# Four rotated token chunks in the prologue, and the first maximum pass, the parameter loads and the first weight loads in its block

**Profiler page.** The page is one execution under the profiler, slowest core; times in us unless marked ns, Lnnn a source line. Parts: engine busy times, 40 slices in busy tenths (PEclk is TensorE's granted clock), DMA queues, the critical chain, the costliest instruction groups (busy, mean ns, idle before and its releaser), DMA issues. The chain is left out here.

```text
span 523.7 us, 14172 instructions; the slowest of 8 cores (521.7 to 523.9 us)
## 1 busy us (share of the span) xinstructions
PE 476.3 (91%) x5058; PEld 352.7 (67%) x5058; DVE 434.1 (83%) x911; ACT 439.1 (84%) x900; POOL 265.3 (51%) x240
## 2 busy tenths in 40 slices
PE   0798999999889999999989789999999999999983
PEld 0454445445467878888868568787787888788762
DVE  5559899994788899999969799999999998999652
ACT  3842899997689998999969989899899999988763
POOL 6041003103578655756743787647656776657500
PEclk9997899999899999999999999999999999999998
DMA  6069801100044222322630144504424321432210
GB/s 150 1 145 194 291 13 42 53 31 2 1 121 109 67 75 77 90 74 81 193 98 1 47 117 117 171 10 116 102 69 162 82 64 49 138 81 72 57 37 10
DMA packets 24148, 44.65 MB, mean 85 GB/s; under 512 B 4752, under 2 KB 9120, under 8 KB 23696
## 3 DMA queue, kind: packets, MB, share of 16 engines
q1 hardware_dynamic: 22672, 41.89, 28.1%
q0 software_dynamic: 688, 1.41, 2.0%
q10 hardware_dynamic: 720, 0.46, 0.4%
HBM read 19.49 MB, written 0.13 MB: 37 GB/s over the span
## 5 line engine op out<-in xcount | busy, mean ns | idle before, releaser
L958 POOL TENSOR_TENSOR rotn<-rot,rnorm 128x512 f32<-128x512 f32 x82 | 84.9, 1045 | 44.7 <-ACT rnorm L1190 40.9
L954 POOL TENSOR_TENSOR rot<-rot 128x512 f32<-128x512 f32 x40 | 51.1, 1278 | 64.5 <-DVE rot L1008 64.3
L526 DVE TENSOR_REDUCE part<-banks 128x2 f32<-128x1024 f32 x64 | 75.2, 1220 | 6.5 <-PE banks L687 5.8
L632 ACT ACTIVATE prob<-ps_e 128x512 f32<-128x512 f32 x128 | 69.3, 597 | 5.7 <-PE ps_e L728 4.1
L1210 ACT ACTIVATE kT<-turns,halves 128x512 f32<-128x512 f32 x84 | 53.5, 696 | 9.6 <-PE turns L1269 8.5
L1280 PE MATMUL banks<-w_hi,x_hi 128*128 128x512 f32 x120 | 56.7, 472 | 5.2 <-issue 4.6
L1008 DVE TENSOR_TENSOR rot<-banks,tab 128x256 f32<-128x256 f32 x156 | 58.0, 413 | 0.0
L1005 DVE TENSOR_TENSOR rot<-banks,tab 128x512 f32<-128x512 f32 x78 | 53.3, 683 | 4.5 <-POOL tab L941 2.5
L1269 PE MATMUL turns<-ident,rotn 128*128 128x128 f32 x328 | 47.3, 276 | 6.2 <-POOL rotn L958 3.8
L947 POOL TENSOR_TENSOR rot<-rot 128x512 f32<-128x512 f32 x38 | 48.0, 1281 | 4.4 <-DVE rot L1008 4.4
L1280 PE MATMUL banks<-w_hi,x_lo 128*128 128x512 f32 x120 | 47.9, 399 | 0.0
(11 more groups left out here) (174 smaller groups left out, 1133.0 us busy)
## 6 DMA issues: line engine op xcount, KB each, us to landing
big<-big SPq DMA_DIRECT2D x120, 128.0 KB, 2.3
w_raw<-in_lqkv SPq DMA_DIRECT2D x18, 512.0 KB, 4.4
big<-big SPq DMA_DIRECT2D x80, 64.0 KB, 2.0
wo_sb<-in_lwo SPq DMA_DIRECT2D x6, 512.0 KB, 6.2
w_sb<-in_lw SPq DMA_DIRECT2D x6, 384.0 KB, 6.6
ks<-w_hi SPq DMA_DIRECT2D x8, 256.0 KB, 8.7
w_sb<-in_lw SPq DMA_DIRECT2D x6, 192.0 KB, 6.6
xin<-in_x_all SPq DMA_DIRECT2D x4, 256.0 KB, 9.1
```

The costliest lines, as they stand in the source:

```text
L526: dve.tensor_reduce(part[:, n % 2, i // CHUNK, :, i % CHUNK:i % CHUNK + 1], ps_s[:, u % SRING], AX.X, ALU.max).then_inc(v_max, 1)
L632: act.activation(prob[:, u % PSLOTS], ps_e[:, ESLOT["exp", u] % ERING], ACT.Exp, scale=GD ** -0.5).then_inc(a_exp, 1)
L954: pool.tensor_tensor(rot[:, 1, HEADS[h]], rot[:, 1, HEADS[h]], rot2[:, 1, HEADS[h]], ALU.add).then_inc(g_addk[h], 1)
L958: pool.tensor_tensor(rotn[:, part, HEADS[h]], rot[:, part, HEADS[h]], rnorm[:, part, HEADS[h]].unsqueeze(2).broadcast_to([P, PAIRS, HD]), ...
```

**Timings so far.**

- time, median of 3 runs: 526.63 us (526.44 to 528.02)
- span of the profiled execution, slowest core (core 7): 523.9 us
- spans of the 8 cores: 521.7 to 523.9 us
- busy share over the span: TensorE, VectorE, ScalarE, GpSimd: 91%, 83%, 84%, 51%
- 36 to 40 us: TensorE, VectorE, ScalarE busy: 4.00, 4.00, 0.00 of 4 us
- 70 to 80 us: TensorE, VectorE, ScalarE busy; granted clock: 10.00, 9.38, 9.68 of 10 us; 1.00
- 50 to 56 us: exponentials of ScalarE; granted clock: 10 in 6 us; 0.50
- 60 to 90 us: instructions of ScalarE: 56 in 30 us

**Reference program.**

```python
x = L0_attn_x                                   # 1 x 2048 x 128
xn = layernorm(x)
s = attention(xn, Wq, Wk, Wv, Wo, bo)           # 16 heads of 8, all 2048 keys, softmax over keys
g = silu(ffn_stack(xn))                         # 6 layers
out = x + s * g

def ffn_stack(x):
    for i in range(6):
        x = local_attention(shift_tokens(x), Wqkv[i], q_scale[i], k_scale[i], Wo[i]) + x
        x = geglu(layernorm(shift_tokens(x)), W1[i], b1[i], W2[i], b2[i]) + x
    return x

def shift_tokens(t):                            # the second half of the channels comes from the token before
    a, s = split(t, 2, -1)
    return concat(a, pad(s, one zero token in front)[:-1])
```

**Change tried.** Each core gets the tokens rotated so that its own buffer of 512 tokens is the first of four chunks; there is no fifth chunk, and the queries and XS are taken from chunk 0 (XS by GpSimd). The key rows of group 0 are moved chunk by chunk, twelve moves of 64 KB in place of three of 256 KB, and the nine moves of the other groups are issued in the prologue's block as well. The maximum pass of duo 0 stands in that block, on score units ordered by chunk, between the last key and value projections; the 26 matmuls without a use that kept TensorE busy beside it (10 ahead of the first unit, 2 ahead of each of the 8 units that follow) are gone. The loads of the parameters (GpSimd) and of the first layer's weights (SyncE), the constants, the high halves of these weights and the load of the table for the exponential stand in the prologue's block too.

```diff
 KEY_PARTS = ((1, 0), (3, 0), (2, 1))
...
-def move_keys(sp, g, part, ks, ksplit, k_in):
+CHUNKS = TILES // BUFT
+
+
+def move_keys(sp, g, part, ks, ksplit, moved, cols=slice(0, SEQ)):
 
     r, half = part
     rows = slice(g * HPG * GD, (g + 1) * HPG * GD)
-    sp.dma_start(ks[r:P:COPIES, g, :].bitcast(F32), ksplit[half][rows].bitcast(F32)).then_inc(k_in[g], 16)
-
-
...
+def negated_maxima(dve, n, part, nmax, mcols, maxima):
+
+    v_max, v_nmax, v_mhi, v_mcols = maxima
+    dve.wait_ge(v_max, UNITS * (n + 1))
+    dve.tensor_reduce(nmax[:, n % 2], part[:, n % 2], AX.X, ALU.max, negate=True).then_inc(v_nmax, 1)
+    dve.wait_ge(v_nmax, n + 1)
+    dve.tensor_copy(mcols[:, n % 2, :, :, 0], nmax[:, n % 2]).then_inc(v_mhi, 1)
+    dve.wait_ge(v_mhi, n + 1)
+    dve.tensor_tensor(mcols[:, n % 2, :, :, MLOW], nmax[:, n % 2], mcols[:, n % 2, :, :, 0].bitcast(F32),
+                      ALU.subtract).then_inc(v_mcols, 1)
+
...
         XT = sb("XT", [P, SEQ])
-        XQ = sb("XQ", [P, OWN])
-        ps = ctx.enter_context(nc.psum_tensor("psA", [P, 8, BANK], F32))
-        psq = ps[:, 5:7, :].rearrange("p b (g q) -> p (b g) q", q=OWN)
+        ps = ctx.enter_context(nc.psum_tensor("psA", [P, 4, BANK], F32))
+        psq = ps[:, 1:3, :].rearrange("p b (g q) -> p (b g) q", q=OWN)
+        ps_s = first["banks"]
+        keybank = (ps_s[:, 0, 0, :], ps_s[:, 1, 0, :], ps[:, 0, :], ps[:, 3, :])
...
         @block.sync
         def _(sp):
-            sp.dma_start(xin[:, 0], x_own.rearrange("(t p) d -> p t d", p=P)).then_inc(x_in[0], 16)
-            for j in range(1, CHUNKS):
-                rows = slice((j - 1) * BUF, j * BUF)
-                sp.dma_start(xin[:, j], x_all[rows].rearrange("(t p) d -> p t d", p=P)).then_inc(x_in[j], 16)
+            for j in range(CHUNKS):
+                sp.dma_start(xin[:, j], x_all[j * BUF:(j + 1) * BUF].rearrange("(t p) d -> p t d", p=P)).then_inc(x_in[j], 16)
+            for share in range(SHARES):
+                cols = slice(share * INNER, (share + 1) * INNER)
+                sp.dma_start(weights["w_raw"][:, cols], lqkv[0, :, cols]).then_inc(weights["w_in"][share], 16)
             sp.dma_start(wout[:], wo).then_inc(cst_in, 16)
             sp.dma_start(bout[:], bo.rearrange("(d a) -> d a", a=1)).then_inc(cst_in, 16)
-            sp.dma_start(xres[:], x_own[BUF - OWN:].rearrange("(t p) d -> p t d", p=P)).then_inc(cst_in, 16)
-            for part in KEY_PARTS:
-                sp.wait_ge(g_const, 4 * HGROUPS + 1)
-                sp.wait_ge(*((a_khi, TILES // BUFT) if part[1] == 0 else (v_klo, TILES // BUFT)))
-                move_keys(sp, 0, part, ks, ksplit, k_in)
+            sp.dma_start(xres[:], x_all[BUF - OWN:BUF].rearrange("(t p) d -> p t d", p=P)).then_inc(cst_in, 16)
+            sp.wait_ge(g_const, 4 * HGROUPS + 1)
+            for c in range(CHUNKS):
+                for piece in KEY_PARTS:
+                    sp.wait_ge(*((a_khi, c + 1) if piece[1] == 0 else (v_klo, c + 1)))
+                    move_keys(sp, 0, piece, ks, ksplit, k_chunk[c], slice(c * BANK, (c + 1) * BANK))
+            for g in range(1, HGROUPS):
+                for piece in KEY_PARTS:
+                    move_keys(sp, g, piece, ks, ksplit, k_in[g])
             sp.wait_ge(cst_in, 48)
 
         @block.gpsimd
...
+            for name, src in sources.items():
+                pool.dma_start(params[name][:], src).then_inc(par, 16)
+            for k, vec in ((0, lqs), (2, lks)):
+                rows, mid = vec.rearrange("(o l) d -> o l d", o=1), HD // 2
+                pool.dma_start(params["scales"][:, k], rows.broadcast_to([P, DEPTH, HD])).then_inc(par, 16)
+                for a, b in ((0, mid), (mid, 0)):
+                    pool.dma_start(params["scales"][:, k + 1, :, a:a + mid],
+                                   rows[:, :, b:b + mid].broadcast_to([P, DEPTH, mid])).then_inc(par, 16)
             pool.wait_ge(g_const, 4 * HGROUPS + 1)
+            pool.wait_ge(a_xt, 1)
+            pool.tensor_copy(XS[0:half, 0:BUF], XT[0:half, 0:BUF]).then_inc(g_xs, 1)
+            pool.tensor_copy(XS[half:, 1:BUF + 1], XT[half:, 0:BUF]).then_inc(g_xs, 1)
+            pool.wait_ge(par, PARAMS * 16)
+            pool.wait_ge(g_xs, 2)
+            pool.tensor_tensor(XS[half:, BUF - OWN:BUF - OWN + 1], XS[half:, BUF - OWN:BUF - OWN + 1],
+                               params["keepcol"][half:], ALU.mult).then_inc(g_xs, 1)
 
         @block.vector
         def _(dve):
...
+            def zeros():
+
+                v_const = first["v_const"]
+                dve.memset(XS[half:, 0:1], 0.0)
+                dve.memset(mcols[:].bitcast(F32), 0.0).then_inc(v_const, 1)
+                dve.memset(first["YS"][:], 0.0).then_inc(v_const, 1)
+                dve.memset(first["eps"][:], EPS).then_inc(v_const, 1)
+                dve.memset(first["tiny"][:, 0:1], -1e-24).then_inc(v_const, 1)
+                dve.memset(first["tiny"][:, 1:2], 1e-24).then_inc(v_const, 1)
+                dve.memset(first["mean_w"][:], 1.0 / DIM).then_inc(v_const, 1)
+
+            def from_identity():
+
+                v_const = first["v_const"]
+                dve.wait_ge(eye_in, 16)
+                dve.tensor_reduce(first["halves"][:], ident[:].rearrange("p (h c) -> p h c", h=2), AX.X,
+                                  ALU.add).then_inc(v_const, 1)
+                dve.tensor_scalar(first["center"][:], ident[:], -1.0 / DIM, None, ALU.add).then_inc(v_const, 1)
+                dve.tensor_copy(first["ident_b"][:], ident[:]).then_inc(v_const, 1)
...
+            def query_rows(b):
+                pair = slice(2 * b, 2 * b + 2)
                 dve.wait_ge(w_in, 64)
-                for b in range(2):
-                    pair = slice(2 * b, 2 * b + 2)
-                    dve.wait_ge(a_qhi, b + 1)
...
+
+            def low_keys(c):
+                cols = slice(c * BANK, (c + 1) * BANK)
+                dve.wait_ge(a_khi, c + 1)
+                dve.tensor_tensor(ksplit[1][:, cols], keybank[c], ksplit[0][:, cols].bitcast(F32),
+                                  ALU.subtract).then_inc(v_klo, 1)
+
+            def reduce(u):
+                c, t = u // OWNT, u % OWNT
+                dve.wait_ge(p_max, u + 1)
+                dve.tensor_reduce(part[:, 0, t, :, c:c + 1], ps_s[:, u % SRING], AX.X, ALU.max).then_inc(v_max, 1)
+
+            zeros()
             for i in range(CHUNKS + 1):
                 for stage, j in ((variance, i - 1), (centered, i), (inverse, i - 1)):
                     if 0 <= j < CHUNKS:
                         stage(j)
-                if i == CHUNKS - 1:
-                    query_rows()
-            for c in range(TILES // BUFT):
-                cols = slice(c * BANK, (c + 1) * BANK)
-                dve.wait_ge(a_khi, c + 1)
-                dve.tensor_tensor(ksplit[1][:, cols], ps[:, c, :], ksplit[0][:, cols].bitcast(F32),
-                                  ALU.subtract).then_inc(v_klo, 1)
+                if i == 0:
+                    from_identity()
+            low_keys(0)
+            query_rows(0)
+            low_keys(1)
+            reduce(0)
+            low_keys(2)
+            reduce(1)
+            low_keys(3)
+            reduce(2)
+            query_rows(1)
+            for u in range(3, UNITS):
+                reduce(u)
+            dve.wait_ge(first["v_const"], 1)
+            negated_maxima(dve, 0, part, nmax, mcols, maxima)
 
         @block.scalar
         def _(act):
             act.preload_act_table_set("sqrt_and_others")
             act.dma_start(ident[:], eye).then_inc(eye_in, 16)
-            act.dma_start(wquery[:], wq).then_inc(w_in, 16)
             for n, src in enumerate((wk, wv)):
                 act.dma_start(w[:, n, :], src).then_inc(w_in, 16)
+            act.dma_start(wquery[:], wq).then_inc(w_in, 16)
             act.dma_start(low_rows[:], qmask).then_inc(w_in, 16)
             act.wait_ge(eye_in, 16)
-            act.activation(ident_r[:], ident[:], ACT.Copy).then_inc(a_ident, 1)
+            act.activation(ident_r[:], ident[:], ACT.Copy)
 
             def square(j):
                 act.wait_ge(v_xc, j + 1)
...
 
             def save_turned(j):
                 act.wait_ge(p_xt, j + 1)
-                if j == 0:
-                    act.wait_ge(v_const, 1)
-                    act.activation(XQ[:], ps[:, OWNBANK, BUF - OWN:], ACT.Copy)
-                    act.activation(XS[0:half, 0:BUF], ps[0:half, OWNBANK, :], ACT.Copy)
-                    act.activation(XS[half:, 1:BUF + 1], ps[half:, OWNBANK, :], ACT.Copy).then_inc(a_xt, 1)
-                else:
-                    act.activation(XT[:, (j - 1) * BANK:j * BANK], ps[:, j - 1, :], ACT.Copy).then_inc(a_xt, 1)
-
-            def high_halves(j):
-
-                if j == 0:
-                    act.wait_ge(p_q, 1)
-                    for b in range(2):
-                        act.activation(qhigh[:, 2 * b:2 * b + 2], psq[:, 2 * b:2 * b + 2], ACT.Copy).then_inc(a_qhi, 1)
-                else:
```

(185 more changed lines are left out.)

62 lines of the change are left out of this document (26 added, 36 removed).

**Outcome.** Run time went up by 0.72%.

The changed kernel takes 530.81 us, median of 4 runs (529.23 to 532.25). The ratio to the kernel before is 1.0072, 95% interval 1.0043 to 1.0100: 0.7% slower, clear of the noise. Its profiled execution took 532.25 us, with a span of 530.4 us on the slowest core (core 2) and 523.1 us on the fastest.

What follows compares the result with a forecast made beforehand. VectorE and the order of work were taken to set the time. Duo 0's exponentials would start 4 to 7 us earlier, less about 0.5 at the block's end, later stages only shifting: 521.2 us, range 518.0 to 524.6.

Steps and rivals of the forecast that it cites:

- an earlier start of the exponentials of the first duo: Duo 0's exponentials would start at 38 to 41 us of work instead of 44.9, a gain of 4 to 7 us.
- the wait for the first key moves: In the prologue, some 2 us of waits for the first key moves, added to VectorE's 13.9 us of work.
- a relief for the later key moves: With the parameter loads earlier, the nine moves of groups 1 to 3 would end at perhaps 38 us instead of 40.5.
- The fifth chunk's removal: In the prologue, without the fifth chunk the statistics should end at about 20.6 us in place of 23.3.
- The maxima at 36.7 us: Duo 0's maxima ready at about 36.7 us, after VectorE's 13.9 us of work and some 2 us of waits.
- The block's end: The prologue block could end after the maxima: key moves of groups 1 to 3 end at 40.5 us, or perhaps 38.
- The start of stage B: About 0.5 us of the gain goes to the block's end and to starting duo 1's pass there.
- The clock: Clock at 0.50 from 46 to 56 us even with filling matmuls; the same stretch expected somewhere, at little more cost.
- its strongest way to the other side: Without filling matmuls the clock falls in prologue and layers, key moves hold the block past 43 us: 528.5 us; slower, chance 0.05.

**Why the prediction was wrong.**

The prediction was 521.2 us, 1% faster, by an earlier start of the exponentials of the first duo. The kernel became slower: 530.81 us, ratio 1.0072 (1.0043 to 1.0100). The step that failed is the wait for the first key moves, put at some 2 us: the parameter loads beside them made it about 7 us longer.

**The main cause: the parameter loads in the prologue.** They were put where GpSimd is free, and the prediction counted their earlier place as a relief for the later key moves. It gave no time to what they do in their new place. From 14 to 27 us they fill the DMA engines (80% of their time between 18 and 22 us), and just then the first chunk of keys has to be moved. Its 64 KB moves landed after 7.0 us in place of 2.0 to 2.1, and VectorE waited 6.6 us for the first scores. With these loads back at the start of stage B and GpSimd's weight work kept off VectorE, the changed kernel took 522.63 us, ratio 0.9922 (0.9901 to 0.9944): first reduction at 23.6 us in place of 30.3, first exponential at 43.1 in place of 51.4, last one ended at 131.9 in place of 140.4. GpSimd's weight work alone kept off VectorE, with the loads left in the prologue, brought the first exponential to 49.4 us, with a ratio of 0.9999 (0.9966 to 1.0032); against that run, putting the loads back as well (and GpSimd's work two duos later, which that run did not need: its duos 1 and 2 took 10.5 us) brought it forward by 6.3 us, to 43.1, and the end of the last exponential by 6.7 us, from 138.6 to 131.9. Timed side by side on one chip, with GpSimd's work held in the same way in both, the loads in the prologue gave 529.55 us and the loads back 523.5. With the loads alone put back and GpSimd's work left free, the time was 527.65 us, ratio 0.9983 (0.9959 to 1.0007): the first exponential came at 43.3 us, but the parameters then landed at 62 to 63 us and released GpSimd's weight work just beside the short VectorE operations that turn the maxima of a duo over to TensorE, which took up to 2.3 us each in place of 0.17. The Trainium skill, "DMA: Bandwidth & Descriptors", section "Issuing engines are not separate DMA queues", says that DMAs started by different engines run on the same 16 DMA engines and interleave; by that rule, moving loads to an idle engine's queue does not take them out of the way, and the trace agrees: 7.0 us with them, 2.0 us behind them.

**The fifth chunk's removal: right.** The last reciprocal, with which the layernorm's statistics end, was expected at about 20.6 us, and stands at 20.5.

**The maxima at 36.7 us: the wait for the first key move was the term that failed.** The prediction put some 2 us of waits on 13.9 us of VectorE's work. The maxima came at 43.4 us on the median core. With the parameter loads back they came at 36.2 us, so the work was sized well and the wait was short by the 7 us that the loads cause. The near hit at 36.2 is in part luck, as these cores mostly ran this stretch at half clock, which the sum did not price: the three that did not, in the run with the loads and the nine other key moves back, had the maxima at 34.7 to 35.2 us.

**The block's end: the time fitted once the loads were back, the reason only in part.** The prediction had SyncE's nine other key moves hold the block until 38 to 40.5 us. With the loads back and GpSimd's work held, stage B started at 39.7 us, but on five of the eight cores it was ScalarE's load of the table for the exponential that ended last, and SyncE's moves on three. In the changed kernel all of this lay behind the late first chunk. SyncE's moves did end last there (2.0 to 2.7 us behind the maxima on most cores, ScalarE 1.7), and stage B started at 46.3 us, later than the maxima of the kernel before (45.1 us): the gain was gone there already. With the nine moves taken out of the block, stage B started 2.1 us behind the maxima instead of 3.0. That run's ratio was 0.9975 (0.9945 to 1.0005), which the 0.9 us do not explain; its first scores also came 1.6 us earlier, ahead of any of these moves, and the changed kernel was not timed beside it. So a share of these moves in the 0.7% beyond 0.9 us is neither shown nor ruled out. With the loads and the moves both back the block still ended 3.3 us behind the maxima on five cores: ScalarE's last operations, which had come into the block as well, ended with the table load 2.9 us behind them. The prediction gave them no time. No run took them out.

**The start of stage B: missed.** The prediction gave about 0.5 us to the block's end and the start of duo 1's pass. From the block's start to the first exponential it took 5.1 us, where the kernel before took 2.2 us from the maxima. A part of that is one operation: with the high weight halves made in the prologue, GpSimd's three low halves ran back to back at the start of stage B, and the operation that makes the low half of the layers' input (x_lo) took 2.33 us beside them. With GpSimd held back it took 0.29 us, and the stretch 4.0 us. Those 4.0 us, in which the maxima and the first scores go through TensorE and ScalarE, remain against the 0.5 that the prediction gave. Before the change GpSimd's three operations ran one to a duo, at 78.7, 89.2 and 99.7 us. The Trainium skill, "SBUF — State Buffer", section "SBUF: two separate sides", says that VectorE and GpSimd take turns at one pair of ports, held for a whole instruction, and that a VectorE operation with two operands in SBUF contends for it with a GpSimd operation that reads SBUF; the trace agrees: x_lo took 2.33 us and ended 0.15 us behind a GpSimd operation of 2.34 us.

**The clock: not the main cause, but not free.** The prediction expected the half clock somewhere at little more cost. It also named, as its strongest way to the other side, a clock that falls in the prologue and again in the layers for want of the filling matmuls (matmuls without a use that keep TensorE busy), and key moves that hold the block past 43 us. All of it came: every core's clock was at half from 25 to 28 us until 32 to 36 us, five cores had it again for a short while between 291 and 298 us, where no core had it before the change, and SyncE issued key moves until 45.5 us on the slowest core. But the block was late because the first chunk was late, and with the loads back it was not. The half clock in the first maximum pass has a price that the prediction left out. In the run with the loads and the nine other key moves back, the three cores at full clock needed 11.7 us from the first reduction to the maxima and began stage B 2.1 us behind them; the five with 5.2 to 7.6 us at half clock needed 12.5 to 13.0 us and began it after 3.3 us, some 2 us in all. This is a comparison of cores and not an experiment, and no run removed the half clock there. Filling matmuls in the kernel with the loads back and GpSimd's work held left the time at 522.90 against 522.63 us, but the clock was still at half in the pass, and those behind the last values delayed stage B by 1.6 us themselves. In the changed kernel itself filling gave 1.0026 (1.0008 to 1.0044), again with a block's end put off by it. The slowest profiled core of the changed kernel lost 4 us to a half clock that lasted until 71 us, where others had full clock from 60 us. How much of the 0.7% the clock makes is not settled.

**Not tried:** the first layer's weight loads, 1.5 MB, also came into the prologue. Between 18 and 22 us SyncE's queue moved only 0.03 MB, so they did not hold the key moves themselves, and with these loads left there and the parameter loads gone the moves landed after 2.1 us. But SyncE's queue kept the DMA engines busy before (86.5% of their time from 10 to 14 us), and so may have pushed the parameter loads onto the key moves.

**What to carry to other kernels.**

Before a load goes into an earlier phase because its engine is idle there, look at what else needs the DMA engines in the stretch in which it will land, not in that in which it is issued: here 1.4 MB of parameters without a hurry put off the first reduction, which waits for key moves of 64 KB, by 7 us. When work is gathered into one block or released by one event, check what was spaced by the old order; GpSimd's operations of 2.3 us each hurt only when they fell beside VectorE's short ones. And an experiment that undoes one part can release something at a new moment, so read its trace for new stalls before the time is believed. Filling matmuls need the same care: put where a block ends, they can cost what the clock gives back.

**What the runs showed of the hardware.**

- Operations of VectorE on 128x4 elements took 2.2 us in place of 0.17 beside a GpSimd operation of 2.3 us. Both a cast with one operand and a subtraction with two were held. The reduction of 128x16 elements just ahead of them took 0.17 us, and reductions that read PSUM took 1.2 us beside the same GpSimd work.
- With the clock at half for 5.2 to 7.6 us of the first maximum pass, the eight reductions and the negation took 12.5 to 13.0 us from the start of the first; at full clock 11.7 us, on other cores of the same execution.
- 0.77 MB from GpSimd's queue took 53.3% of the 16 DMA engines' time from 18 to 30 us in the changed kernel, where 0.58 MB of SyncE's took 15.9%.

```profile
q0 software_dynamic: 340, 0.77, 53.3%
q1 hardware_dynamic: 530, 0.58, 15.9%
```

These two lines are from the DMA view of core 2 after the change, of 18 to 30 us: MB for MB the parameter loads held the engines for 2.5 times as long (53.3 / 0.77 = 69% per MB against 15.9 / 0.58 = 27%).
